# A two-layer graph attention kernel: from quads of shared groups to a projected table and sorted rows

## The chip, the cores and the metric

The kernel runs on all 8 cores of one Trainium2 chip, two dies of four cores. Each core computes 512 of the 4096 rows and exchanges nothing with the others. The metric is the device time of the slowest core, in microseconds (us).

## The reference

Two layers over 4096 nodes, width 512, 8 heads of 64. `adj` is 4096 x 4096 with a chance of 0.00195 for each entry, so a row has 8 neighbours on average.

```python
# layer 0 (graph attention)
h = relu(layernorm(x));  hp = einsum('nd,hdf->hnf', h, W)
f_src, f_dst = einsum('hnf,hf->hn', hp, a[:, :F]), einsum('hnf,hf->hn', hp, a[:, F:])
e = leaky_relu(f_src[:, :, None] + f_dst[:, None, :], 0.2)
att = softmax(where(adj > 0, e, -9e15))
x = x + elu(concat_heads(att @ hp))
# layer 1 (queries from the nodes, given keys x2 and values v)
q = relu(layernorm(x)) * 64**-0.5
x = x + concat_heads(softmax(where(adj > 0, q @ x2.T, -9e15)) @ v)
```

A row with no neighbour gets the mean over all nodes.

## The kernel before

Each core loads its 512 rows of `adj` in four tiles. ScalarE turns them into a mask (L962), VectorE finds the neighbours of each row (L579), and TensorE sorts the rows by degree with one-hot matmuls. The sorted rows are dealt into G = 36 groups of B = 16 rows, so that a group has at most 128 neighbours in all; a group's neighbours lie one a partition.

Layer 0 doesn't project the nodes. For each group GpSimd gathers 128 rows of `x` with an indirect DMA (L475), VectorE and ScalarE normalise them (L696, L1001), TensorE transposes them (L1192) and multiplies by the weights folded into the score vectors (`wrep`, L1285), which gives every neighbour's score against 16 rows x 8 heads. VectorE and ScalarE make the softmax (L726 to L740, L1021), TensorE transposes the weights back and sums the normalised rows (L1270). Only the sums are projected, one set of eight groups at a time (`project`, L1298).

Layer 1 gathers keys and values (L484), transposes the keys (L1192, copied by ScalarE at L953), scores them (L1345), and sums the values (L1325), with transposes before and after.

Four groups make a quad; nine quads go through all engines, layer 1 three quads behind layer 0 (`LAG = 3`). Each engine has its program written out in this order, and every hand-over is a semaphore. In between, the means for rows with no neighbour are made from all of `x` and `v`: SyncE loads chunks of two tiles, VectorE and ScalarE normalise (L808, L1089), GpSimd adds them up (L493, L497). GpSimd also issues every gather and every store (L501), in program order. After the sparse part stands a dense fallback that runs only if some row's degree or a group's size is over its cap.

Matmuls on fp32 appear as two records each, transposes as one.

## Time and profile before

| | us |
|---|---|
| median of 3 runs | 415.76 (413.89 to 420.59) |
| profiled execution, slowest core (core 3), span | 412.3 |
| spans of all cores in it | 378.7 to 412.3 |
| busy: PE, DVE, ACT, POOL | 228.6, 227.0, 209.2, 178.1 |
| DMA moved | 58.6 MB, 142 GB/s over the span |

The span runs from the first to the last instruction of a core. The page gives no other time of its own for the profiled execution; its span stands 3.5 us under the median of the runs. PE is TensorE, DVE VectorE, ACT ScalarE, POOL GpSimd and SP SyncE. "Idle before, releaser" names what an engine waited for; "issue" means that the profile shows nothing.

### The profile page before, as it was taken

How to read it: one execution, taken by the hardware profiler on the slowest of the kernel's cores; microseconds unless marked ns; L12 is line 12 of the kernel's file. 1: busy time of each engine (PE TensorE's matmuls, PEld its weight loads, DVE VectorE, ACT ScalarE, POOL GpSimd, SP SyncE). 2: the span in 40 equal slices, each digit the busy share in tenths (PEclk: the TensorE clock that was granted, in tenths of full speed). 3: DMA queues.
4: the chain of work that ended last, by engine and by line, in shares of the span. 5: the costliest groups of instructions: out<-in, count | busy, mean ns of one | idle time of the engine just before them, and what ended most of it. 6: DMA issues, size and time to landing. Idle time of an engine off the chain costs nothing.

```text
span 412.3 us, 6690 instructions; the slowest of 8 cores (378.7 to 412.3 us)
## 1 busy us (share of the span) xinstructions
PE 228.6 (55%) x1907; PEld 170.7 (41%) x1907; DVE 227.0 (55%) x582; ACT 209.2 (51%) x564; POOL 178.1 (43%) x148
## 2 busy tenths in 40 slices
PE   0000014311537585975968867678788799776600
PEld 0000013300227372944747546357565567544500
DVE  0389866400487586767656867468773524133420
ACT  1466921300256656685647886476864424446200
POOL 6403635775008384844644836656355402000010
PEclk9999999999976878789869989969989989669865
DMA  8999004899403627361575573764440601400000
GB/s 228 324 330 329 27 1 116 209 264 305 150 1 105 202 77 231 94 213 46 156 238 172 166 248 102 213 219 107 153 154 14 211 4 39 167 23 2 2 36 6
DMA packets 19002, 58.60 MB, mean 142 GB/s; under 512 B 1996, under 2 KB 1996, under 8 KB 18448
## 3 DMA queue, kind: packets, MB, share of 16 engines
q0 software_dynamic: 8864, 30.68, 23.6%
q1 hardware_dynamic: 10096, 27.44, 21.8%
q8 instruction: 17, 0.28, 0.3%
q14 instruction: 25, 0.20, 0.1%
HBM read 57.06 MB, written 1.31 MB: 142 GB/s over the span
## 4 chain that ended last, share of the span: by engine, by line
PE 33%; issue 19%; DVE 18%; ACT 15%; DMA 5%; another core or an unknown queue 4%; DVEq 1%; ACTq 0%; POOL 0%; SPq 0%; POOLq 0%
PE psum L1192 8%; PE psum L1270 7%; PE psum L1285 5%; DMA ring<-in_adj 4%; PE psum L1298 4%; PE psum L1345 2%; ACT p L1058 2%; ACT xa L1089 2%; ACT ring L1001 2%; DVE nm L747 2%; ACT kT L953 2%; DVE aggT L579 1%; PE psum L1373 1%; DVE hT L408 1%
## 5 line engine op out<-in xcount | busy, mean ns | idle before, releaser
L1192 PE MATMUL psum<-cst,ring 128*128 128x128 f32 x288 | 56.3, 340 | 44.2 <-issue 19.3
L493 POOL TENSOR_TENSOR x_sum<-x_sum,xa 128x1024 f32<-128x1024 f32 x16 | 37.7, 2354 | 81.4 <-ACT xa L1089 81.4
L1192 PEld LDWEIGHTS psum<-cst,ring 128*128 128x128 f32 x288 | 40.5, 174 | 58.4 <-issue 57.9
L484 POOL DMA_INDIRECT ring<-in_kv,idx x36 | 34.3, 953 | 45.3 <-PE psum L1325 31.8
L1270 PE MATMUL psum<-a,ring 128*128 128x128 f32 x288 | 40.9, 304 | 16.0 <-DVE a L715 9.3
L1270 PEld LDWEIGHTS psum<-a,ring 128*128 128x128 f32 x288 | 38.3, 215 | 18.9 <-issue 18.7
L475 POOL DMA_INDIRECT ring<-in_x,idx x36 | 34.9, 968 | 12.6 <-issue 8.1
L497 POOL TENSOR_TENSOR v_sum<-v_sum,va 128x1024 f32<-128x1024 f32 x16 | 37.8, 2360 | 0.0
L1285 PE MATMUL psum<-hT,wrep 128*128 128x512 f32 x72 | 34.2, 619 | 0.0
L408 DVE COPY hT<-psum 128x512 f32<-128x512 f32 x18 | 12.4, 690 | 33.6 <-issue 15.5
L953 ACT ACTIVATE kT<-psum 128x512 f32<-128x512 f32 x36 | 20.7, 595 | 17.2 <-PE psum L1192 12.1
L1089 ACT ACTIVATE xa<-xa,anb,arstd 128x512 f32<-128x512 f32 x32 | 24.3, 809 | 9.8 <-DVE anb L819 9.8
L1001 ACT ACTIVATE ring<-ring,nb,rstd 128x512 f32<-128x512 f32 x36 | 26.4, 803 | 3.6 <-DVE nb L708 2.9
L953 ACT ACTIVATE hT<-psum 128x512 f32<-128x512 f32 x18 | 10.9, 604 | 33.9 <-remote 30.1
L1201 PE MATMUL psum<-hot,bf_before 128*128 128x100 bf16 x1 | 0.2, 244 | 49.5 <-DVE hot L591 49.5
L953 ACT ACTIVATE aggT<-psum 128x512 f32<-128x512 f32 x36 | 20.9, 595 | 11.4 <-PE psum L1270 11.4
L962 ACT ACTIVATE ring<-ring 128x4096 bf16<-128x4096 int32 x4 | 14.5, 3617 | 19.3 <-DMA ring<-in_adj 19.3
L696 DVE BATCH_NORM_STATS2 st<-ring 128x6 f32<-128x512 f32 x36 | 22.4, 677 | 2.7 <-DMA ring<-in_x,idx 2.7
L501 POOL DMA_INDIRECT out<-y,row_out x5 | 5.0, 1010 | 43.1 <-DVE y L803 42.8
L579 DVE FIND_INDEX8 aggT<-ones,ring 128x8 uint32<-128x520 bf16 x32 | 22.0, 693 | 0.0
L1298 PE MATMUL psum<-aggT,w_sb 128*64 128x128 f32 x320 | 21.2, 292 | 1.5 <-issue 1.5
L808 DVE BATCH_NORM_STATS2 ast<-xa 128x6 f32<-128x512 f32 x32 | 20.5, 681 | 2.7 <-DMA xa<-in_x 2.7
(186 smaller groups left out, 507.3 us busy)
## 6 DMA issues: line engine op xcount, KB each, us to landing
ring<-in_adj SPq DMA_DIRECT2D x4, 2048.0 KB, 16.7
xa<-in_x SPq DMA_DIRECT2D x16, 512.0 KB, 3.8
va<-in_kv SPq DMA_DIRECT2D x16, 512.0 KB, 4.2
w_sb<-in_w SPq DMA_DIRECT2D x1, 1024.0 KB, 17.7
cst<-in_consts SPq DMA_DIRECT2D x1, 681.0 KB, 4.7
ring<-in_x,idx POOLq DMA_INDIRECT x36
ring<-in_kv,idx POOLq DMA_INDIRECT x36
v_sum<-in_a SPq DMA_DIRECT2D x1, 512.0 KB, 18.6
```

The costliest lines, as they stand in the source:

```text
L475: pool.indirect_dma_start(xr[:, q % RING, g, :], None, x, bass.IndirectOffsetOnAxis(at, 0)).then_inc(x_in[q % RING][g], 16)
L484: pool.indirect_dma_start(kvr[:, q % RING, g].rearrange("p k d -> p (k d)"), None, kv, bass.IndirectOffsetOnAxis(at, 0)).then_inc(kv_in[q ...
L493: pool.tensor_tensor(x_sum[:], x_sum[:], xa[:, c % 2], ALU.add).then_inc(x_added, 1)
L497: pool.tensor_tensor(v_sum[:], v_sum[:], va[:, c % 2], ALU.add).then_inc(v_added, 1)
L579: last = dve.max_index(nth[:, k % 2, s * TOP:(s + 1) * TOP], ones8[:], mask[:, k % 2, s, :])
L953: return act.activation(to, of, ACT.Copy)
L1001: act.activation(xr[:, q % RING, g, :], xr[:, q % RING, g, :], ACT.Relu, bias=nb[:, q % 2, g, :], scale=rstd[:, q % 2, g, :]).then_inc(h_d ...
L1089: last = act.activation(xa[:, c % 2, t, :], xa[:, c % 2, t, :], ACT.Relu, bias=anb[:, c % 2, t, :], scale=arstd[:, c % 2, t, :])
L1192: last = pe.transpose(bank[:, c * P:(c + 1) * P], of(c), ident)
L1270: last = pe.matmul(agg[n % 2][:, c * P:(c + 1) * P], xr[:, q % RING, g, c * P:(c + 1) * P], a0[:, g, :], start=True, stop=True)
L1285: last = pe.matmul(sc0, wrep[:, 1, c].rearrange("p b h -> p (b h)"), hT[:, c, :], start=False, stop=c == ND - 1)
L1298: last = pe.matmul(rowp[k * F:(k + 1) * F, pair * P:(pair + 1) * P], w_sb[:, c, h * F:(h + 1) * F], aggT[:, c, h, :], start=c == 0, stop=c ...
```

## The change

Layer 0 is turned round. Every core first projects all 4096 nodes and writes them to a table in DRAM (`tab`, 4096 x 528: 512 features, 8 scores as neighbour, 8 scores as source). Each of 32 node tiles is normalised by GpSimd (a subtraction and a product; the ReLU goes with the copy out of the transpose on ScalarE), transposed, and multiplied by `w_ext`, in two halves of 264 columns. SyncE loads the tiles in chunks of two, with the adjacency tiles between them, and stores the table in the same chunks. The mask, the neighbour search, the ranking and the sorting of rows run beside it; TensorE's part of them stands at tiles 22 and 25.

The 512 rows, sorted by degree, then lie one a partition in four tiles with 24, 11, 9 and 7 neighbour slots (`CAPS`). A slot is one indirect DMA of 128 rows, from the table or from keys and values; an unused slot has an index out of bounds and moves nothing. Scores are elementwise on VectorE: in layer 0 a sum of two gathered numbers a head, in layer 1 a product with the query and a reduction over 64 features (`score1`, `reduce1`). Weighing multiplies the gathered features by the weight of slot and head: VectorE takes the batches with an even number in one instruction each, ScalarE the odd ones with one instruction a head and slot. TensorE sums the slots with matmuls by the identity. No weight or key is transposed.

The tiles are taken in the order 9, 11, 24, 7 slots (k = 0 to 3). VectorE's program is: layer 0 of k=0 and k=1, layer 1 scores and weights of both, layer 0 of k=2 and k=3, layer 1 of k=2, layer 1 of k=3; `soften` is the shift by the maximum, `share` the reciprocal of the sum, `outputs0` and `residual0` the end of layer 0, `result` that of layer 1. ScalarE follows with the exponentials, its weights and the queries. The slots live in two rings of 28 and 24, and a gather waits until the sums of what lies in its place are done (`FREE0`, `FREE1`). The average of `v` is taken by TensorE from loads of SyncE that begin when the last tile is projected. The ordinary copies, memsets and index arithmetic are left out here.

```diff
+XBUFS = 8
...
+SUM_POOL = 11
+RANK_AT = 22
+SORT_AT = 25
...
+CAPS = (24, 11, 9, 7)
+TILES = (2, 1, 0, 3)
+BATCHES = {0: (4, 4, 4, 4, 4, 4), 1: (4, 4, 3), 2: (5, 4), 3: (4, 3)}
+RING0 = 28
+RING1 = 24
...
+    places, frees, at, owner = {}, {}, 0, {}
+    for k, b in ALL:
+        n = batches(k)[b]
+        if at + n > size:
+            at = 0
+        places[k, b] = at
+        frees[k, b] = 1 + max([owner.get(at + i, -1) for i in range(n)])
+        for i in range(n):
+            owner[at + i] = NTH[k, b]
+        at += n
+    return places, frees
...
+                    store_table(c)
+                sp.wait_ge(mm_done, NT)
+                for c in range(NCH):
                     if c >= 2:
+                        sp.wait_ge(v_summed, c - 1)
+                    sp.dma_start(vb[:, c % 2], v_t[:, c * CH:(c + 1) * CH, 1, :]).then_inc(v_in[c % 2], 16)
             @block.gpsimd
...
+                def normalise(c):
+                    pool.wait_ge(rstd_done, c + 1)
+                    for t in range(CH):
+                        m = c * CH + t
+                        last = pool.tensor_scalar(xb[:, c % XBUFS, t, :], xb[:, c % XBUFS, t, :], negm[:, m:m + 1],
+                                                  rstd[:, m:m + 1], ALU.add, ALU.mult)
+                    last.then_inc(norm_done, 1)
...
+                def gather_table(k, b):
+                    when(pool, summed0, FREE0[k, b])
+                    for n, s in enumerate(range(slots(k, b).start, slots(k, b).stop)):
+                        pool.indirect_dma_start(rows0(k, b)[:, n, :], None, tab,
+                                                bass.IndirectOffsetOnAxis(idx[:, TILES[k], s:s + 1], 0),
+                                                bounds_check=last_node, oob_is_err=False).then_inc(h_in[k, b], 16)
...
                 pool.wait_ge(rows_ready, 1)
+                gather_row(0)
+                pool.wait_ge(idx_ready, 1)
+                pool.wait_ge(cleared, 3)
+                gather_kv(0, 0)
+                normalise(NCH - 2)
+                gather_kv(0, 1)
+                normalise(NCH - 1)
+                gather_row(1)
+                for b in range(3):
+                    gather_kv(1, b)
+                gather_row(2)
+                gather_row(3)
+                gather_kv(2, 0)
+                for b in range(HBUFS):
+                    pool.wait_ge(tab_out[b], 16 * ((NCH - b + HBUFS - 1) // HBUFS))
+                pool.wait_ge(sum_pe, NCH - SUM_POOL)
+                gather_source(0)
                 for b in range(2):
+                    gather_table(0, b)
+                gather_source(1)
+                for b in range(3):
+                    gather_table(1, b)
+                gather_source(2)
+                for b in range(6):
+                    gather_table(2, b)
+                gather_source(3)
+                for b in range(1, 4):
+                    gather_kv(2, b)
+                for b in range(2):
+                    gather_table(3, b)
+                store(0)
+                gather_kv(2, 4)
+                gather_kv(2, 5)
+                store(1)
+                for b in range(2):
+                    gather_kv(3, b)
+                store(2)
+                store(3)
+                for b in range(2):
...
+                def score1(k, b):
+                    dve.wait_ge(query_done, k + 1)
+                    dve.wait_ge(kv_in[k, b], 16 * batches(k)[b])
+                    keys, n = rows1(k, b, 0), batches(k)[b]
+                    of = query[:, k % 2, :].rearrange("p (h f) -> p h f", h=H)[:, None]
+                    dve.tensor_tensor(keys, keys, of.to_broadcast((P, n, H, F)), ALU.mult).then_inc(product_done, 1)
...
+                         ).then_inc(hp_done, 1)
+                deviations(0)
+                deviations(1)
+                keep_hT(0)
+                halves = {0: (0, 0), 1: (0, 1), 4: (1, 0), 5: (1, 1), 8: (2, 0), 9: (2, 1), 12: (3, 0), 13: (3, 1)}
+                for m in range(NT):
+                    if m % CH == 0 and m // CH + 2 < NCH:
+                        deviations(m // CH + 2)
+                    if m + 1 < NT:
+                        keep_hT(m + 1)
+                    keep_hp(m)
+                    if m in halves:
+                        half_mask(*halves[m])
...
+                def weigh0(k):
+                    for b in range(len(batches(k))):
+                        if (k, b) in ON_ACT[0]:
+                            for n in range(batches(k)[b]):
+                                s = slots(k, b).start + n
+                                for h in range(H):
+                                    of = features0(k, b)[:, n, h, :]
+                                    last = act.activation(of, of, ACT.Copy, scale=e0[:, k % 2, s, h:h + 1])
+                            last.then_inc(weighted0[True], 1)
...
+                def project(m):
+                    pe.wait_ge(tr_read, m + 1)
+                    if m >= 2:
+                        pe.wait_ge(hp_done, m - 1)
+                    for half in range(2):
                         for c in range(ND):
+                            last = pe.matmul(hp[m % 2][:, half, :], hT[:, m % 2, c * P:(c + 1) * P],
+                                             w_ext[:, c, half * HALF:(half + 1) * HALF], start=c == 0,
+                                             stop=c == ND - 1)
+                    last.then_inc(mm_done, 1)
...
+                def average_v(chunks):
+                    for c in range(averaged[0], averaged[0] + chunks):
+                        pe.wait_ge(v_in[c % 2], 16 * (c // 2 + 1))
+                        if c == 0:
...
+                            last = pe.matmul(mean_v, share[:], vb[:, c % 2, t, :], start=c == 0 and t == 0,
+                                             stop=c == NCH - 1 and t == CH - 1)
+                        last.then_inc(v_summed, 1)
+                    averaged[0] += chunks
...
+                def sum0(k):
+                    for b in range(len(batches(k))):
+                        if b == 0 and k >= 2:
+                            pe.wait_ge(osum_done, k - 1)
+                        scalar = (k, b) in ON_ACT[0]
+                        pe.wait_ge(weighted0[scalar], count_on(0, scalar, k, b))
+                        for n in range(batches(k)[b]):
+                            last = pe.matmul(acc0[k % 2], ident, features0(k, b)[:, n],
+                                             start=b == 0 and n == 0,
+                                             stop=b == len(batches(k)) - 1 and n == batches(k)[b] - 1)
+                        last.then_inc(summed0, 1)
...
+                sum0(0)
+                sum0(1)
+                average_v(4)
+                sum1(0)
+                average_v(2)
+                sum1(1)
+                average_v(4)
+                sum0(2)
+                average_v(4)
+                sum0(3)
+                average_v(2)
+                sum1(2)
```

## Rows read from the trace of the kernel before

**Rows 1.** Spans and mean granted clock of two of the cores.

```profile
core 3: 412.3 us, clock 0.887
core 5: 378.7 us, clock 0.889
```

**Rows 2.** The page of core 3: the chain that ended last, by engine.

```profile
PE 33%; issue 19%; DVE 18%; ACT 15%; DMA 5%; another core or an unknown queue 4%; DVEq 1%; ACTq 0%; POOL 0%; SPq 0%; POOLq 0%
```

**Rows 3.** Stretches of core 3: engines' busy time, clock, DMA share, GB/s.

```profile
82.00:88.00 6.00, 1.09 (x4) 0.72 (x4) 0.00 (x0) 0.60 (x1) 4.65 (x6) 1.00 1.01 285
94.00:100.00 6.00, 1.08 (x4) 0.71 (x4) 0.42 (x1) 0.00 (x0) 4.47 (x5) 1.00 0.99 307
```

**Rows 4.** Timeline of core 3: start, duration, instruction, idle before it.

```profile
93.73 0.69 DVE L408 COPY hT<-psum 128x512 f32<-128x512 f32 x1 [15.46 <-issue]
...
104.00 0.60 ACT L953 ACTIVATE hT<-psum 128x512 f32<-128x512 f32 x1 [19.87 <-remote]
```

**Rows 5.** Timeline of core 3: first adjacency tile, and the four one-hots.

```profile
13.37 3.62 ACT L962 ACTIVATE ring<-ring 128x4096 bf16<-128x4096 int32 x1 [11.02 <-DMA ring<-in_adj]
...
52.90 3.48 DVE L609 TENSOR_SCALAR aggT<-cst,rank 128x640 bf16<-128x640 f32 x4
```

**Rows 6.** Groups by form on GpSimd: busy us, mean ns, idle before.

```profile
L493 POOL TENSOR_TENSOR x_sum<-x_sum,xa 128x1024 f32<-128x1024 f32 x16 | 37.7, 2354 | 81.4 <-ACT xa L1089 81.4
...
L442 POOL TENSOR_SCALAR other<-cst 128x128 bf16<-128x128 f32 x8 | 4.8, 602 | 2.7 <-DMA cst<-in_consts 2.7
```

**Rows 7.** Timeline of core 3, TensorE: matmuls of 512 columns, and transposes.

```profile
84.28 1.09 PE L1192 MATMUL psum<-cst,ring 128*128 128x128 f32 x4 [4.94 <-issue]
...
108.42 4.97 PE L1285 MATMUL psum<-hT,wrep 128*128 128x512 f32 x8
...
133.11 3.65 PE L1285 MATMUL psum<-hT,wrep 128*128 128x512 f32 x8
...
219.95 0.66 PE L1401 MATMUL psum<-cst,vo 128*128 128x128 f32 x4
```

**Rows 8.** Stretches of core 3, as in rows 3.

```profile
100.00:150.00 50.00, 27.90 (x124) 21.09 (x124) 32.38 (x81) 24.94 (x56) 16.80 (x10) 0.80 0.35 114
...
334.00:350.00 16.00, 15.84 (x204) 13.17 (x203) 6.25 (x13) 5.30 (x10) 2.35 (x3) 1.00 0.08 14
```

**Rows 9.** Groups by form on VectorE and ScalarE.

```profile
L1001 ACT ACTIVATE ring<-ring,nb,rstd 128x512 f32<-128x512 f32 x36 | 26.4, 803 | 3.6 <-DVE nb L708 2.9 <-issue 0.6
...
L970 ACT ACTIVATE x_sum<-x_sum 128x64 f32<-128x64 f32 x64 | 15.3, 240 | 1.6 <-POOL x_sum L453 1.6
...
L740 DVE TENSOR_TENSOR p<-p,rden 128x512 f32<-128x512 f32 x9 | 6.2, 692 | 0.9
...
L1078 ACT ACTIVATE em<-em 128x512 f32<-128x512 f32 x5 | 3.1, 630 | 0.5
```

**Rows 10.** Timeline of core 3: gathers, one beside a VectorE instruction.

```profile
67.45 0.98 DVE L639 TENSOR_TENSOR aggT<-ed,cst 128x800 f32<-128x800 f32 x1
67.83 1.43 POOL L475 DMA_INDIRECT ring<-in_x,idx  x1 [0.27 <-issue]
...
211.68 0.94 POOL L484 DMA_INDIRECT ring<-in_kv,idx  x1 [0.27 <-issue]
212.89 0.94 POOL L484 DMA_INDIRECT ring<-in_kv,idx  x1 [0.27 <-issue]
```

**Rows 11.** DMA issues to landing, us: core 5, then core 3.

```profile
ring<-in_kv,idx POOLq DMA_INDIRECT x36, 7.1
...
xs<-in_xo,row_in POOLq DMA_INDIRECT x5, 3.5
```

**Rows 12.** Timeline of core 3: the last store.

```profile
396.50 0.98 POOL L501 DMA_INDIRECT out<-y,row_out  x1 [1.75 <-DVE y L803]
```

More of the change, by code:

```diff
@@ new lines, in store @@
+                def store(k):
+                    pool.wait_ge(y_done, k + 1)
+                    t = TILES[k]
+                    pool.indirect_dma_start(out, bass.IndirectOffsetOnAxis(row_in[:, t:t + 1], 0), y[:, k % 2, :],
+                                            None).then_inc(y_out[k % 2], 16)
+                normalise(0)
+                normalise(1)
+                pool.memset(rest1[:, MASKW:], 0.0).then_inc(cleared, 1)
+                for c in range(NCH - 4):
+                    normalise(c + 2)
+                    if c < SUM_POOL:
+                        add_chunk(c)
@@ L568, in shortlist @@
                             yield dve.match_replace(dst[:, p, :], got, src[:, p, :], 0.0).then_inc(chain, 1)
+                for c in range(4):
+                    statistics(c)
                 dve.wait_ge(sets, 6)
+                ahead = 4
                 for k in range(RT + 1):
@@ new lines, in reduce1, with scores1 @@
+                def reduce1(k, b):
+                    dve.wait_ge(product_done, NTH[k, b] + 1)
+                    if k >= 2 and b == 0:
+                        when(dve, weighted1[True], count_on(1, True, k - 2, len(batches(k - 2)) - 1))
+                    dve.reduce_sum(e1[:, k % 2, slots(k, b), :], rows1(k, b, 0), AX.X).then_inc(scores_done, 1)
+                def scores1(k):
+                    last = len(batches(k)) - 1
+                    score1(k, 0)
+                    for b in range(last):
+                        score1(k, b + 1)
+                        reduce1(k, b)
+                    reduce1(k, last)
@@ L1062, in keep_o1T @@
-                def keep_o1T(q):
-                    s, half = set_of(q), slice((q % 2) * QG * B, (q % 2 + 1) * QG * B)
-                    act.wait_ge(tr_done["ot"], q + 1)
-                    if s and q % 2 == 0:
-                        act.wait_ge(tr_done["o1"], s)
-                    bank = tr[ORDER["ot", q] % 2].rearrange("p (g c b k) -> p g c b k", g=QG, c=ND, k=2)
-                    for k in range(2):
-                        part = slice(k * F, (k + 1) * F)
-                        last = copy(o1T[part, :, half].rearrange("p c (g b) -> p g c b", g=QG), bank[part, :, :, :, k])
-                    read(last, ("ot", q))
@@ L1377, in average_v @@
-                def average_v():
-                    pe.wait_ge(v_added, NCHUNK)
-                    pe.wait_ge(aggT_done[0], G // 2)
-                    for t in range(CH):
-                        last = pe.matmul(agg[0], share[:], v_sum[:, t, :], start=t == 0, stop=t == CH - 1)
-                    last.then_inc(mean_ps, 1)
-                def transpose_o0(s):
-                    pe.wait_ge(o0T_done, s + 1)
-                    transposes(("o0", s), lambda c: o0T[:, c * P:(c + 1) * P])
@@ new lines, in _ @@
+                pe.wait_ge(wa_kept, 1)
+                transposes(0)
+                for m in range(NT):
+                    if m + 1 < NT:
+                        transposes(m + 1)
+                    if m == RANK_AT:
+                        rank_rows()
+                    if m == SORT_AT:
+                        sort_rows()
+                    project(m)
+                    if m % CH == 0 and m // CH - 1 >= SUM_POOL:
+                        add_chunk(m // CH - 1)
+                count_spills()
@@ L1766, in _, with constants @@
                             attend(s1, u, lambda j: kvh[:, j, 1, :])
[L1769 removed]
+def constants(core):
     import numpy as np
     k = np.arange(P)
[L1773 removed]
     f = np.zeros((P, NCONST), np.float32)
```

1627 lines of the change are left out of this document (581 added, 1046 removed).

## The prediction

> **What bounds the kernel now.** I read the spans of all cores first: core 3 takes 412.3 us, core 5 only 378.7, with nearly the same mean clock [rows 1]. Then the chain of work that ended last: TensorE holds a third, waits without a visible cause 19%, VectorE 18%, ScalarE 15% [rows 2]. So no engine is full. The time is a relay through four engines: gather, transpose, score, transpose back, sum, project, for nine quads of groups. The stretches and the timeline then show what is special on the slow die. From 82 to 108 us the DMA engines are full at about 300 GB/s [rows 3], and meanwhile VectorE sits 15.5 us and ScalarE 19.9 us before a copy that needs neither data from DMA nor a free engine [rows 4]. Core 5 has no such gap. The reader is to see two parts in the 412: about 380 of relay and about 25 to 30 of standing still behind full DMA queues.
>
> **The change, part by part.** It replaces the relay by two stages with a table in DRAM between them, so I sum along one path and say at each joint which engine comes last. The reference inputs fit the slot caps: by each core's sorted degrees, the largest is at most 21 and those at ranks 128, 256 and 384 are 10, 8 and 6, against caps 24, 11, 9 and 7. So the dense fallback isn't entered.
>
> *Opening, to 30 us.* The adjacency of 2 MB behind 0.7 MB of constants landed at 13.4 us [rows 5]; 1.6 MB of constants and weights land by about 9. Sixteen transposes at the lower clock (0.27 us each, [rows 7]), the copies, 32 short matmul records for the score weights and three copies out bring ScalarE to its first deviations at about 20. GpSimd's memsets are over by then. Its normalise has no row: two inputs of 512 columns cost half of 2354 ns, 1.2 us, and 128 columns with one input cost 602 ns, 2.4 us if all of that grows with width [rows 6]. I take 1.0 us a tile (one input less than the first), 0.6 to 2.4. TensorE projects from 25 us, at first at the lower clock, and the first tile ends at 30.
>
> *Projection, to 170 us.* Eight records of 512 columns are four real matmuls of fp32 and take 3.65 us at the upper clock, 4.97 where it was still rising; four transposes take 0.66 against 1.09 [rows 7]. A tile has four transposes (0.43) and eight matmuls of 264 columns (16 records of 223 ns, 3.56): 4.0 us. 31 further tiles are 124 us. ScalarE has 0.5 + 0.6 of copies in it, VectorE its scans, GpSimd 2.0 + 2.4 per two tiles: covered. Uncovered are four chunk sums (2 x 0.85 each, 6.8), ranking and sorting (1.3), and two waits. At tile 22 ScalarE waits for statistics 13, which VectorE runs only after the ranking chain. The four one-hots took 3.48 at 640 columns [rows 5], about 2.8 at 512; with the rest it's some 9 us against 4 of cover: 5.5 lost. At tile 28 the normalise stands behind six gathers on GpSimd: 1.5 lost, 4 by the dear end. 30 + 124 + 6.8 + 1.3 + 7 = 169, call it 170. All this is at the upper clock. The densest stretch of before, 16 us with TensorE 99% busy, was granted 1.00; over 50 us the worst is 0.80, in a stretch with holes in TensorE's work [rows 8].
>
> *The joint, 176 us.* Slot indices are there at about 138. From then GpSimd issues 24 gathers of keys and values and 4 of rows; one every 1.21 us [rows 10], 34 us, and two normalises of 2: free at 176. The last piece of the table is sent at 171 and must land, 5 us: 176 as well. The two meet; a cheaper projection alone would gain nothing.
>
> *Second stage, 223 us.* Prices: VectorE 0.69 us for 512 columns of two inputs, of which 0.53 is width [rows 9], so 0.53 a slot and 0.16 an instruction for weighing, for the product and for its reduction. ScalarE's weighing is one instruction of 64 columns a head, eight a slot. Such a copy took 240 ns; two pointers raised a 512-column one from 630 to 803, so one costs 87; back to back an instruction hides 70 (26.4 us for 36 of 803) [rows 9]: 0.24 with some rounding down for the next. 12 slots are 96 of them, 22.5 us. A sum on TensorE is 0.85 a slot. A gather lands 5 us after issue, between 3.5 and 7.1 [rows 11]. Counted from 176:
> Tile k=0 (9 slots) has landed at 16, is softened at 18, weighed by ScalarE at 25.5 and summed on a cold TensorE at 31. k=1 (11 slots) is summed at 47.5, and VectorE has its output at 48. Scores of layer 1 cost 1.07 a slot: k=0 to 58.5, residual, k=1 to 75; weighing, softening to 80; then VectorE waits to 88 for ScalarE's four slots and TensorE. It starts on k=2 (24 slots) at 95 and on its weights at 98. VectorE is done with its half at 105, but TensorE stands in four chunks of the average of v, of which two must still be loaded (9 us), to 111, and then sums 24 slots, 20.5: 131.5. Output, residual and softening of k=3 to 138; its sum stands behind four more chunks: 149. Scores of 24 slots take 27, to 176; residual and softening to 181. ScalarE weighs 12 slots to 203. In that time the keys of k=3 can't be fetched before the first sum of k=2 frees their slots (189), so they land at 201, are scored at 207, weighed and summed at 220, written at 221.5, and the store is issued by 223. Here GpSimd has 86 issues, 104 us: covered.
>
> *End.* From the last store's issue (396.5 + 1.0) to the end of the span were 14.8 us [rows 12]; that block is unchanged. 176 + 223 + 15 = 414. The median of the runs stood 3.5 us above the span of before, so 417, against 415.8: no change. The 25 to 30 us of the old gap are gone in this sum, and about 30 us of waits that didn't exist have come.
>
> **Two places where a page and a row differ.** In rows: TensorE is granted 1.00 in a full stretch of 16 us [rows 8]. The Trainium skill (TensorE: Matmul & The Clock Gate, in Seeing it yourself) has a rule against this change: once three cores of a die run dense matmuls the die goes to 13/16 of its clock and stays there while the load lasts. By the row the stage is 145 us long, by the rule's 13/16, an estimate, 124 becomes 153. That no stretch here is as long as the new stage is why I keep it as a rival. Second, in rows: a gather's issue of 0.95 us took 1.43 where a VectorE instruction with two SBUF inputs ran 0.98 us beside it [rows 10]. The skill (SBUF — State Buffer, Who interferes with whom) says that such an instruction and a GpSimd one that reads SBUF exclude each other. The trace agrees in that pair. Weighing and products are such instructions, up to 2.8 us long; by the rule the 27 later gathers of keys would take some 2 us instead of 1.21. They have 15 us of room before k=2's scores, so by either the sum is nearly the same.
>
> **Rivals.**
> (a) *Faster, about 396.* The stage's waits are shorter than I make them: TensorE isn't cold at the three restarts (2.5 each), ScalarE's copies come every 0.17 us, not 0.24, which takes 7 off the second of its 12-slot blocks and 2 off the last, and the ranking wait is hidden by VectorE being early, which brings the slot indices forward too (5): 21 off 417. For it: 64-column copies with a read of the accumulator between them came at 0.24 a pair. Against it: the pointer's 87 ns stands in rows.
> (b) *Slower, about 442: the projection is held below the upper clock.* At the 0.80 of the 50 us stretch [rows 8] its 124 + 7 us become 164, 33 longer. GpSimd's gathers then no longer set the joint, which takes back 6 to 9. Slower by over 2% begins at a granted clock of about 0.9: 131 / 0.9 is 15 more, less the 6 to 9. For it: eight cores in one long dense stage, which before hasn't. Against it: rows 8.
> (c) *Slower, about 432: the gap of before comes back.* From 138 to 185 the keys (11 MB), stores and rows ask for over 300 GB/s, as from 82 to 108. If engines stand again for 15 to 20 us, or the last stores land that much later, all is added at the joint. For it: four cores of one die had it. Against it: in this stretch each engine issues few instructions.
> (d) The change does what it says only if the table is read after it is written; the waits on all three store semaphores are there, so this has no share.
>
> **Chances.** My sum 0.36 (it spreads from 405 to 426), (a) 0.32, (b) 0.16, (c) 0.13, anything else 0.03. A measurement here can tell about 2% (8.3 us) from no change. Faster than 407.5: most of (a) and the low edge of the sum, 0.36. Within 2%: 0.32. Slower than 424: (b), (c), the upper edge, 0.32. The sum's own range is 405 to 426; with both sides most of the rivals are needed, and the price of normalise and of landing adds 5 on either side of them: 386 to 443.
>
> **What would show it.** Right: TensorE near 95% busy from 30 to 170 us with about 4.0 us a tile at clock 1.00; a hole of some 5 us at tile 22; GpSimd's first table gather at 176; VectorE idle around 80 to 88 and 107 to 130; ScalarE the last before the final sums; keys of k=3 issued only after k=2's first sum. Wrong: a granted clock near 0.8 in the projection; a normalise of over 2 us; gathers of over 1.5 us; a stretch from 140 to 180 in which all engines stand while DMA is full; or a joint more than 8 us from 176.

## The result: 458.6 us, slower, and the profile after

The changed kernel takes 458.64 us (median of 5 runs, 453.93 to 461.71) against 415.76 (5 runs, 413.89 to 420.59) of the kernel before on the same chip: a ratio of 1.10, interval 1.0733 to 1.1266. The forecast was 417.0, range 386 to 443. An execution counts as slow when one die is over 1% behind the other at a lower clock, or when it is over 1.5% above the fastest of its kernel; ratios use the other executions alone (here 458.64 and 453.93), medians and ranges use all. "A core stands" below means that some of its engines start no instruction although the data and buffers they need are there; "the joint" is the first gather from the table.

The page's first line, and the spans of four cores after; they answer to [rows 1].

```profile
span 457.0 us, 3984 instructions; the slowest of 8 cores (433.9 to 457.0 us)
...
core 0: 435.2 us, clock 0.843
core 1: 457.0 us, clock 0.846
...
core 3: 454.8 us, clock 0.820
...
core 5: 434.7 us, clock 0.851
```

Before, the four cores of one die took 402 to 412 us and those of the other about 380; now two cores take 455 to 457 and six take 434 to 438. So the cores that did not stand before are 55 us slower: the change costs more than the headline, which compares a standing core with a standing core. The clock isn't what sets core 1 apart: it has 0.846 where core 0, 22 us shorter, has 0.843.

The groups of the page of core 1 give the prices (busy, mean ns, idle before):

```profile
L993 PE MATMUL psum<-w_buf,ring 128*128 128x264 f32 x512 | 125.1, 398 | 10.6 <-ACT ring L855 6.3
...
L446 POOL DMA_INDIRECT ring<-in_kv,idx x51 | 55.9, 1097 | 115.9 <-PE psum L1082 103.0
...
L895 ACT ACTIVATE ring<-ring,e 128x64 f32<-128x64 f32 x184 | 45.3, 333 | 4.9 <-issue 4.6
...
L412 POOL TENSOR_SCALAR ring<-ring,negm,rstd 128x512 f32<-128x512 f32 x32 | 24.3, 766 | 20.3 <-ACT rstd L849 20.2
```

Stretches of core 1, columns as in [rows 3] (busy us of TensorE, its weight loads, VectorE, ScalarE and GpSimd, then clock, DMA share, GB/s): the middle of the projection, and 10 us shortly before its end.

```profile
60.00:110.00 50.00, 50.00 (x252) 42.88 (x251) 33.31 (x100) 24.69 (x48) 24.95 (x19) 1.00 0.50 135
...
170.00:180.00 10.00, 4.76 (x17) 2.76 (x15) 0.00 (x0) 0.60 (x1) 5.70 (x6) 0.97 1.00 306
```

The projection is as dense as forecast, at clock 1.00. Then TensorE falls to half and ScalarE to one instruction, while GpSimd gathers and DMA is full. (VectorE's 0.00 says nothing: it has had no work since 141 us.) The timeline of core 1, tile 22 first, then the way to the joint:

```profile
123.41 0.30 ACT L848 ACTIVATE lnv<-mv,eps_c 128x2 f32<-128x2 f32 x1 [7.00 <-DVE negm L536]
...
124.79 5.46 PE L993 MATMUL psum<-w_buf,ring 128*128 128x264 f32 x16 [4.46 <-ACT ring L855]
```

```profile
171.61 0.60 ACT L855 ACTIVATE ring<-psum 128x512 f32<-128x512 f32 x1 [3.11 <-remote]
181.22 1.11 ACT L823 ACTIVATE ring<-psum 128x528 f32<-128x528 f32 x2 [9.01 <-remote]
...
175.84 0.38 PE L993 MATMUL psum<-w_buf,ring 128*128 128x264 f32 x1 [0.47 <-issue]
177.30 0.38 PE L993 MATMUL psum<-w_buf,ring 128*128 128x264 f32 x1 [1.08 <-issue]
...
155.93 0.99 POOL L446 DMA_INDIRECT ring<-in_kv,idx  x1 [0.27 <-issue]
...
176.06 0.99 POOL L446 DMA_INDIRECT ring<-in_kv,idx  x1 [0.27 <-issue]
190.49 0.96 POOL L431 DMA_INDIRECT fs<-tab,row_fs  x1 [13.44 <-DMA tab<-ring]
```

From 154.7 to 177.1 GpSimd issues 18 gathers with nothing between them. Near their end TensorE gets one matmul every 1.45 us, and ScalarE waits 9 us before a copy whose matmuls ended at 167.8; both go on in full about 4 us after the last gather. On core 0 ScalarE stands 12.2 us and goes on 1.3 us after it. The last pieces of the table leave that much later, and the joint comes at 190.5 instead of 176. The joint of core 0, and that of core 5, on the die that doesn't stand, with its output of k=2 and its last store:

```profile
188.81 0.96 POOL L431 DMA_INDIRECT fs<-tab,row_fs  x1 [11.33 <-DMA tab<-ring]
```

```profile
179.55 0.96 POOL L431 DMA_INDIRECT fs<-tab,row_fs  x1 [4.65 <-DMA tab<-ring]
320.86 0.69 DVE L677 TENSOR_TENSOR work<-psum,rden 128x512 f32<-128x512 f32 x1 [29.02 <-PE psum L1070]
416.47 1.00 POOL L453 DMA_INDIRECT out<-sum_buf,row_in  x1 [11.15 <-DVE sum_buf L762]
```

The second place, on cores 1 and 3 alone (core 1; then the same work on core 0):

```profile
230.65 0.35 ACT L895 ACTIVATE ring<-ring,e 128x64 f32<-128x64 f32 x1 [0.38 <-issue]
...
234.35 0.35 ACT L895 ACTIVATE ring<-ring,e 128x64 f32<-128x64 f32 x1 [1.12 <-issue]
...
246.82 0.20 ACT L908 ACTIVATE rrstd<-rlnv 128x1 f32<-128x1 f32 x1 [8.51 <-remote]
...
244.69 7.70 PE L1070 MATMUL psum<-ring,cst 128*128 128x512 f32 x14 [13.01 <-remote]
...
249.02 0.21 DVE L699 TENSOR_SCALAR rnb<-rmv,rrstd 128x1 f32<-128x1 f32 x1 [18.65 <-remote]
...
247.39 1.00 POOL L437 DMA_INDIRECT ring<-tab,idx  x1 [0.27 <-issue]
```

```profile
222.98 7.73 ACT L895 ACTIVATE ring<-ring,e 128x64 f32<-128x64 f32 x32
...
383.00 1.01 POOL L446 DMA_INDIRECT ring<-in_kv,idx  x1 [59.60 <-PE psum L1082]
...
392.80 3.98 DVE L707 TENSOR_TENSOR ring<-ring,work 128x2048 f32<-128x2048 f32 x2 [10.94 <-issue]
...
417.15 1.00 POOL L453 DMA_INDIRECT out<-sum_buf,row_in  x1 [10.98 <-DVE sum_buf L762]
```

Core 0 weighs a tile at 0.24 us an instruction; on core 1 the last eight come 0.73 to 1.47 apart, and then TensorE, ScalarE and VectorE stop, all while GpSimd's gathers run without a break from 190.5 to 248.4, 1.27 us apart where the others stand. Two things speak against a simple rule. TensorE and ScalarE go on at 244.7 and 246.8, before that stream ends. And cores 0 and 2, of the same die, issue as unbroken a stream there and don't stand.

The last three rows are core 0's end: GpSimd waits 59.6 us, until the large tile's first sum, before it issues the keys of the last tile, and VectorE waits 10.9 us for them, both as forecast. Core 0 reached the joint 9.3 us later than core 5 and issues its last store only 0.7 us later. What the standing cost at the joint was thus taken back: TensorE and VectorE were waiting later for other things, among them pieces of v (9.9 us of TensorE on core 5, 8.1 on core 0).

### The profile page after: what moved, and what is told of

The parts are those of the page before. It is cut to its first block, busy times and chain, and to the rows that moved or that the text cites. A ratio compares the mean times of both kernels' runs of the same rounds, so it can differ in the third digit from the quotient of the medians.

```text
span 457.0 us, 3984 instructions; the slowest of 8 cores (433.9 to 457.0 us)
## 1 busy us (share of the span) xinstructions
PE 293.1 (64%) x1000; PEld 185.2 (41%) x1000; DVE 197.1 (43%) x362; ACT 163.6 (36%) x516; POOL 185.2 (41%) x168
## 4 chain that ended last, share of the span: by engine, by line
PE 43%; issue 15%; DVE 14%; another core or an unknown queue 9%; DMA 6%; POOL 4%; ACT 3%; DVEq 1%; ACTq 0%; SPq 0%; POOLq 0%
PE psum L993 23%; PE psum L1082 8%; PE psum L1070 5%; PE psum L983 3%; DVE ring L707 3%; POOL ring L446 2%; DVE ring L745 2%; DVE e L713 2%; DMA w_buf<-in_w 2%; DMA tab<-ring 2%; PE psum L974 2%; ACT ring L895 1%; PE psum L1058 1%; DMA ring<-tab,idx 1%
## 5 line engine op out<-in xcount | busy, mean ns | idle before, releaser
L993 PE MATMUL psum<-w_buf,ring 128*128 128x264 f32 x512 | 125.1, 398 | 10.6 <-ACT ring L855 6.3
L993 PEld LDWEIGHTS psum<-w_buf,ring 128*128 128x128 f32 x512 | 98.1, 197 | 28.1 <-issue 12.3
L1082 PE MATMUL psum<-ring,cst 128*128 128x512 f32 x102 | 51.8, 669 | 59.8 <-DVE ring L745 59.3
L1070 PE MATMUL psum<-ring,cst 128*128 128x512 f32 x102 | 51.4, 663 | 41.0 <-DVE ring L669 20.8
L437 POOL DMA_INDIRECT ring<-tab,idx x51 | 54.9, 1076 | 20.9 <-issue 13.2
L1082 PEld LDWEIGHTS psum<-ring,cst 128*128 128x128 f32 x102 | 21.4, 215 | 90.2 <-issue 90.2
L1070 PEld LDWEIGHTS psum<-ring,cst 128*128 128x128 f32 x102 | 21.5, 216 | 70.5 <-issue 70.3
L895 ACT ACTIVATE ring<-ring,e 128x64 f32<-128x64 f32 x184 | 45.3, 333 | 4.9 <-issue 4.6
L930 ACT ACTIVATE ring<-ring,e 128x64 f32<-128x64 f32 x184 | 44.4, 334 | 0.4
L1058 PE MATMUL psum<-w_buf,share 128*128 128x512 f32 x64 | 31.6, 634 | 14.0 <-DMA w_buf<-in_kv 14.0
L707 DVE TENSOR_TENSOR ring<-ring,work 128x2048 f32<-128x2048 f32 (+2 forms) x13 | 28.8, 2244 | 12.0 <-DMA ring<-in_kv,idx 11.3
L412 POOL TENSOR_SCALAR ring<-ring,negm,rstd 128x512 f32<-128x512 f32 x32 | 24.3, 766 | 20.3 <-ACT rstd L849 20.2
L713 DVE TENSOR_REDUCE e<-ring 128x32 f32<-128x2048 f32 (+2 forms) x13 | 28.7, 2236 | 0.0
L983 PE MATMUL psum<-cst,ring 128*128 128x128 f32 x128 | 20.0, 283 | 4.8 <-POOL ring L412 4.8
```

Of the source, the lines that this page charges most:

```text
L437: pool.indirect_dma_start(rows0(k, b)[:, n, :], None, tab, bass.IndirectOffsetOnAxis(idx[:, TILES[k], s:s + 1], 0), bounds_check=last_node ...
L707: dve.tensor_tensor(keys, keys, of.to_broadcast((P, n, H, F)), ALU.mult).then_inc(product_done, 1)
L713: dve.reduce_sum(e1[:, k % 2, slots(k, b), :], rows1(k, b, 0), AX.X).then_inc(scores_done, 1)
L895: last = act.activation(of, of, ACT.Copy, scale=e0[:, k % 2, s, h:h + 1])
L930: last = act.activation(of, of, ACT.Copy, scale=e1[:, k % 2, s, h:h + 1])
L983: last = pe.transpose(tr[m % 2][:, c * P:(c + 1) * P], xb[:, (m // CH) % XBUFS, m % CH, c * P:(c + 1) * P], ident)
```

## The experiments

Each run shares its runs of the kernel before (medians 415.2 to 416.8) with the others of its call. The runs of this section used four chips, and on each the cores that stand belong to one die, not always the same: cores 0 to 3 in the first four runs below, in the every-third and every-second runs and in the shifted one, cores 4 to 7 in the others. The changed kernel was not run again beside them.

**Bytes or gathers?** Keys and values ahead of the joint are gathered from row 0 only where the index allows, so almost nothing moves:

```
-  bounds_check=last_node
+  bounds_check=first_node if NTH[k, b] < 6 else last_node
```

So layer 1's scores of these slots are left out.

> The 24 gathers of keys and values ahead of the joint are issued as before but move almost nothing (every index above 0 is out of bounds), so layer 1's scores of these slots are left out. Theory A (the full DMA queues starve the engines of instructions while the last tiles are projected, and hold back the last store): GpSimd's issues are the same, but TensorE loses its trickle at 171 to 181 us and the first table gather starts at 176 to 179 instead of 190; the whole is 11 to 14 us shorter, 444 to 447 against 458.6. Rival (the joint is late by GpSimd's own work, or by the store's way to DRAM): the first table gather stays at 187 to 190 and the time within 3 us of 458. The gap of cores 1 and 3 at 230 to 249 isn't touched by either.

Measured: 457.26 us. A stretch and ScalarE of core 0:

```profile
170.00:180.00 10.00, 3.52 (x17) 2.76 (x15) 0.00 (x0) 0.57 (x1) 6.37 (x7) 0.81 0.22 53
```

```profile
179.43 0.61 ACT L824 ACTIVATE ring<-psum 128x528 f32<-128x528 f32 x1 [11.44 <-remote]
```

DMA is 22% busy and ScalarE stands 11.4 us all the same; first table gather at 186 to 188 on this die, for 188 to 190. On core 5 of the other die it came at 176.1 instead of 179.6: there full queues were the only delay. So full queues cost the joint some 1 to 5 us, and fall as the cause of the standing.

**Without these gathers.** All 24 after the first table gathers (in short):

```
-  gather_kv(0, 0); gather_kv(0, 1); gather_kv(1, 0..2); gather_kv(2, 0)   # ahead of the joint
+  gather_kv(0, 0..1); gather_kv(1, 0..2)       # after gather_table(1, 0..2)
+  gather_kv(2, 0)                              # after gather_source(3)
```

> All keys and values are gathered after the joint: those of k=0 and k=1 between the table gathers of k=1 and of k=2, those of k=2 after the table's. Theory A: the joint moves from 190 to about 177, since neither the queues nor GpSimd hold it, and VectorE meets its keys in time (k=0 landed 45 us after the joint, needed at 49; k=1 at 59, needed at 60): 12 us less, about 446. If the gap of cores 1 and 3 comes from traffic after the joint it stays or grows, as 40 per cent more is moved there. Rival (GpSimd's order binds): what is saved ahead of the joint is paid back after it, since 86 issues become 110 at 1.27 us: k=2's table rows come later than VectorE wants them, and the time stays within 4 us of 458.

Measured: 481.44 us (470.46 to 506.03), but the first table gather at 171 to 176 on every core. The standing of the second place grew with the longer stream: in the profiled run (474.37) TensorE of core 1 starts nothing for 33.0 us. The standing at the joint went, and the other cost more.

**ScalarE's part, and v.** Layer 0 weighed on VectorE alone (`ON_ACT[0] = set()`); and v loaded 64 columns wide (its average is then of stale columns).

> VectorE weighs all slots of layer 0, ScalarE none: 184 instructions of 64 columns are gone from ScalarE, six of up to 2048 are added to VectorE. Theory B (on cores 1 and 3 ScalarE and TensorE get their instructions slowly while table rows and v are being moved, whatever the engine's program): the gap stays, perhaps at another place, and the spread between cores 1 and 3 and the others stays near 20 us. Rival B2 (ScalarE's many short instructions outrun their supply): the gap goes, and all cores end within 5 us of each other. On the undisturbed cores: k=0 gains 3 us, k=1 3, k=2 nothing, as TensorE's sum is the bound there; some 5 us in all.

> The 16 loads of v carry 64 of their 512 columns, so the rest of the average of v is left out; sums and instructions are the same. Theory B (traffic after the joint slows the instruction supply on cores 1 and 3): the loads' 8 MB are gone from there, the gap of 20 us shrinks or goes. Rival B2: it stays. The waits of TensorE for the chunks of v (14 us in all, most of it covered) go: 3 to 5 us less on every core.

Measured: 445.66 and 457.46 us. Without the 184 instructions the second standing is gone (spans 431 to 443), the first is not (joint at 187 to 189). With fewer bytes of v cores 1 and 3 still end 13 us and more behind cores 0 and 2 in the profiled run (448.41), and 19 to 24 in two of the other three, so bytes of v are not its cause. The other die took 429 to 431 there, some 5 us less than with all of v.

**How long the stream is, or whether it breaks.** Four runs: 15 of the gathers late; GpSimd waiting for ScalarE's weighing of k=1 (the edit below); all 24 late with layer 0 on VectorE; 15 late with that wait.

```
   for b in range(3): gather_table(1, b)
+  pool.wait_ge(weighted0[True], count_on(0, True, 1, len(batches(1)) - 1))
```

> Of the 28 gathers ahead of the first table gather, the 15 of the 11-slot tile and of the 24-slot tile are issued after the table gathers; GpSimd's stream before the joint ends at about 157 us instead of 177. Theory G (instructions reach ScalarE and TensorE late on die 0 while GpSimd issues gathers without a pause, whatever bytes these move): ScalarE has no wait from outside at 162 to 181, the first table gather is at 174 to 177 on all cores, and since the stream after it is longer and still unbroken, the standing of cores 1 and 3 stays: 445 to 465, other cores 423 to 432. Rival P (the standing belongs to this place of the program, gathers or not): first table gather at 187 to 190 on die 0.

> GpSimd waits, after the table gathers of the second tile, until ScalarE has weighed that tile's slots; the same gathers otherwise. Theory G: the standing of cores 1 and 3 around 230 to 250 us goes away as the stream has a pause where ScalarE works, the first table gather stays at 187 to 190; the gathers of the 24-slot tile still land before VectorE needs them: 434 to 441. Rival (the standing has nothing to do with GpSimd's stream): cores 1 and 3 stay 18 to 22 us behind, 452 to 462.

> Both edits together: all 24 gathers of keys and values after the first table gathers, and layer 0 weighed on VectorE alone (184 ScalarE instructions fewer). Theory G: first table gather at 171 to 176 on all cores and no standing on cores 1 and 3, as ScalarE has little to load: 422 to 432. Rival (the long stream then starves whichever engine is next, VectorE and TensorE): cores 1 and 3 at 440 to 475.

> The 15 gathers after the joint as in the first of this set, with GpSimd's wait for ScalarE's weighing of the second tile ahead of them. Theory G: first table gather at 174 to 177, no standing on cores 1 and 3: 420 to 429. Rival P: 434 to 441 with the first table gather at 187 to 190. Rival that GpSimd's stream plays no part: 440 to 460.

Measured: 464.47 (459.71 to 481.87); 444.41 (ratio 1.0731, interval 1.0615 to 1.0846); 444.27 (1.0701, 1.066 to 1.0742); 445.6 (1.0767, 1.0642 to 1.0892). The first table gather came at 171 to 179 on all cores in the three with late gathers, as theory G has it, and the pause ended the second standing (spans 428 to 442) without touching the first (joint at 185 to 190 on the die that stands). But the last two missed by 12 and 17 us. In the last, TensorE of core 5 stood in the sum of k=2 instead, matmuls 2.9 us apart at 322 to 325, under another unbroken stream; that is 5 us of it. Both forecasts also counted the joint's gain in full. The runs say otherwise: with the second standing gone it is 444 to 446 us whether the joint still stands (444.41, and 445.66 with layer 0 on VectorE) or not (444.27).

**Short breaks.** The changed kernel, with two memsets on GpSimd after every fourth gather of the table or of keys and values (cut):

```
+  if gathers[0] % 4 == 0:
+      for _ in range(2):
+          pool.memset(const("iota"), 0.0).then_inc(air, 1)
```

> The changed kernel with two short GpSimd memsets (512 columns, about 0.5 us each) after every fourth gather, otherwise the same. Theory G1 (instructions are held back only while gathers follow each other without a break): no wait of ScalarE from outside at 162 to 181, the stream ahead of the joint ends at about 184 us and sets it (first table gather at 184 to 188 on all cores), no core stands at 230 to 250: 434 to 443. Theory G2 (each gather holds them back, breaks of 1 us don't help): ScalarE waits 9 us and more on one die ahead of the joint, first table gather at 190 or later there, and one or two cores stand 10 to 20 us later on: 450 to 466.

Measured: 444.12 us, spans 436 to 443 on all eight cores, first table gather at 182 to 186. On this chip cores 4 to 7 are the die that stands (403 to 415 us against 381 to 385 in a run of the kernel before). Timeline of core 5:

```profile
174.91 0.61 ACT L837 ACTIVATE ring<-psum 128x528 f32<-128x528 f32 x1 [4.55 <-issue]
...
172.22 0.99 POOL L459 DMA_INDIRECT ring<-in_kv,idx  x1 [0.27 <-issue]
173.21 1.18 POOL L418 MEMSET cst<- 128x512 f32 x2
174.56 0.97 POOL L438 DMA_INDIRECT xs<-in_xo,row_in  x1 [0.16 <-issue]
...
223.00 7.73 ACT L909 ACTIVATE ring<-ring,e 128x64 f32<-128x64 f32 x32
```

The same gathers with 1.2 us of other work after every four: ScalarE has its last copy at 174.9 instead of 181, right behind its matmuls, and its k=1 weighing in 7.7 us. GpSimd, longer now, sets the joint. The memsets also spread the gathers, 1.53 us apart in the mean for 1.26, so this run doesn't tell a break from a lower rate.

**Does it explain the kernel before?** Further rows of core 3 before, beside [rows 4]:

```profile
65.27 0.95 POOL L475 DMA_INDIRECT ring<-in_x,idx  x1 [3.78 <-DVE idx L655]
...
98.61 0.94 POOL L484 DMA_INDIRECT ring<-in_kv,idx  x1 [0.27 <-issue]
124.95 2.34 POOL L493 TENSOR_TENSOR x_sum<-x_sum,xa 128x1024 f32<-128x1024 f32 x1 [25.40 <-ACT xa L1089]
```

The only unbroken stream there ends at 99.6; ScalarE, stopped at 84, goes on at 104. On core 5 the same stream, 65.1 to 99.7, holds nothing. Later the gathers of core 3 come four at a time, and no engine waits over 5 us without a releaser. Three runs put memsets into the kernel before: two after every fourth gather (rows not counted), one after every third, one after every second of all.

> The kernel before the change, with two memsets of 512 columns on GpSimd after every fourth gather. Its first gathers follow each other without a break from 65 to 99 us, and on one die ScalarE stood from 84 to 104. Theory G1 (the standing comes from gathers without a break): it goes away, the span falls from 412 to 385 to 397, and the core of the other die stays at about 380: 388 to 400 us. Rival (the gap of before is full DMA queues, as the prediction took it): 411 to 418.

> The kernel before the change with one memset of 512 columns (0.54 us) after every third gather, the gathers of rows counted too. In the earlier run with two memsets after every fourth gather of nodes or keys, seven gathers still followed each other at 90 to 98 us and ScalarE stood 9.7 us there. Theory G1: with never more than three in a row nothing stands; the disturbed die falls to the 380 to 392 of the other: 384 to 396 us. Rival (one memset is too short a break here): 402 to 416.

> The same with a memset after every second gather. If breaks end the standing and cost only GpSimd's time: within 3 us of the run with every third, 384 to 398. If the standing is rather a matter of how many gathers are issued in the stretch, not of breaks: both alike near 404.

Measured: 404.05; 406.43 (ratio 0.9787, interval 0.9673 to 0.9902); 401.14 us (396.51 to 403.97; before 415.19). All faster: their longest run is 409.75, the shortest of the kernel before 413.78; whether the every-third run gains over 2% its interval leaves open. None reaches the 384 of a die that doesn't stand: in the last two the standing die's cores still take 386 to 405 against 381 to 387 of the other. ScalarE of core 3 in the every-third run:

```profile
91.72 0.60 ACT L969 ACTIVATE hT<-psum 128x512 f32<-128x512 f32 x1 [8.96 <-remote]
```

On three of its cores ScalarE waits 7.5 to 9.0 us in one piece, though never more than three gathers follow each other. So an unbroken stream isn't needed for it: in this stretch breaks shorten the standing and don't end it. 0.54 us after two gathers does more than after three, but also spreads the gathers further. The 401 is the best of all versions.

**A place in the program, or the stream?** 64 one-column copies more on ScalarE in the opening:

```
+  for n in range(64): copy(spare[:, n:n + 1], eps_c[:])
```

> The changed kernel with 64 copies of one column more on ScalarE in the opening, where it waits for weights. Theory F (the standing is ScalarE loading its next block of instructions, whose place in the program is fixed): 64 instructions of shift move the standing by some 5 tiles of the projection or by half a weighing block, so ahead of the joint it changes its place or goes away, and so do the waits of one or two cores at 230 to 250. Theory G alone (whatever ScalarE is to do next is held while gathers follow each other, wherever it stands in its program): the wait from outside at 162 to 181 on one die and that at 230 to 250 stay where they are, 452 to 464.

Measured: 457.47 us (455.05 to 486.9); first standing where it was (core 1):

```profile
169.38 0.60 ACT L858 ACTIVATE ring<-psum 128x512 f32<-128x512 f32 x1 [2.42 <-remote]
179.71 1.11 ACT L823 ACTIVATE ring<-psum 128x528 f32<-128x528 f32 x2 [9.73 <-remote]
```

The second didn't stay: on core 1 ScalarE already falls to 0.74 us and more an instruction at 212, in the weighing of k=0, and again at 234. But it did the same with empty gathers (the first run), where nothing was shifted. And the changed kernel's core 1 shows no packet of an instruction queue between 208 and 262 us, while its engines stop and go on again. So a wait for the next block of instructions is unlikely at either place; what is held seems to be whatever the engine is to start.

**How far the change could go.** The 24-slot tile last (`TILES = (2, 1, 3, 0)`, ring of 32 rows, the 15 gathers late, the pause in, some steps of the other engines in another order), as it is and with two memsets every eight gathers; then without the pause, with breaks every four and ScalarE weighing only four of its slots (`b == 1`), two memsets or one; and the late 15 gathers with breaks, in the old order of tiles.

> The 24-slot tile goes last instead of the 7-slot one, with a ring of 32 rows so that its rows are gathered early; GpSimd's gathers of keys and values after the joint and its pause as in the run before, TensorE's averages of v in another order. First table gather at 174 to 178; TensorE, VectorE and ScalarE no longer wait for keys of a last tile that can only be fetched when the large one is summed: the second stage takes 204 to 212 us instead of 230, so 398 to 410 where nothing stands. Theory G: on one die an engine still stands 10 to 16 us where it must load instructions while GpSimd gathers on: 408 to 424 for the slowest core.

> The run before with two short GpSimd memsets after every eighth gather. Theory G1: no core stands, 400 to 412, below the run before if that one has a standing die. Theory G2: as the run before plus up to 8 us for the later gathers, 414 to 430.

> The 24-slot tile last, GpSimd's pause out and two memsets after every fourth gather in, and ScalarE weighs only one batch of four slots of the 24-slot tile, VectorE the other 20. Where ScalarE's 96 instructions (23 us) ended last ahead of each sum of this tile, TensorE's 24 matmuls (20.4) now do: 8 us less in layer 0 and 8 in layer 1 against the 240 from the first table gather to the end that an undisturbed core took with ScalarE's half: 176 + 224 = 400, range 394 to 410. Theory G2 (memsets don't help): one die 10 to 20 us longer.

> The same with one memset after every fourth gather instead of two (a break of about 0.6 us instead of 1.2). If 0.6 us is enough: 2 to 6 us less than the run before, 392 to 406. If not: one die stands 10 us or more, 405 to 430.

> The changed kernel with its 15 gathers for the second and third tile after the joint and two memsets after every fourth gather, nothing else. Theory G1: both of the losses that the prediction did not have are gone, first table gather at 174 to 178 on all cores and no standing in the second stage: 426 to 436, some 25 below the changed kernel, and near the prediction's 417 plus the second stage's 7 and the breaks. Rival: 440 to 460.

Measured: 435.31 (425.43 to 487.14), 435.28, 423.28, 417.97 (415.38 to 419.83) and 442.61 us. All took more than forecast. In the first two a core still stood in the profiled run (450 and 448 against 417 to 431), but the three runs of the first without such a core, 425.43 to 426.82, also lie above its 398 to 410. In the next two the breaks' own time was left out of the sum. Halving it gave 5.3 us back, so by an estimate from these two runs it is some 11 of the 23 us that the first of them lay above 400; the rest is open. The end of the first (core 2), then of the fourth (core 3):

```profile
365.01 23.01 ACT L930 ACTIVATE ring<-ring,e 128x64 f32<-128x64 f32 x96
...
372.90 23.05 PE L1083 MATMUL psum<-ring,cst 128*128 128x512 f32 x46 [3.25 <-ACT ring L930]
```

```profile
358.66 7.79 ACT L943 ACTIVATE ring<-ring,e 128x64 f32<-128x64 f32 x32
...
366.60 21.42 PE L1096 MATMUL psum<-ring,cst 128*128 128x512 f32 x46 [3.30 <-ACT ring L943]
```

TensorE ends 7.9 us after ScalarE in the first, 21.6 in the fourth: the bound has gone to the 24 sums, as forecast. With one short break after four gathers no core lags (spans 407 to 413), and the change only draws level with the kernel before (415.46), which still has its standing die. The last run says once more that the two losses don't add: the joint came at 176 to 181, no core stood as before, yet it took 442.61, close to 7 us above its forecast range and 2 us below the runs whose joint still stood. Breaks lengthen GpSimd, and TensorE waits 8.5 us for a piece of v at 297 on core 1.

## Why the prediction was wrong, step by step

*Projection:* right in the main. A tile takes 4.00 us where nothing waits, as summed, and TensorE of core 5 ends its last at 169.3 for 170. It was busy 50.0 of 50 us from 60 to 110 on all cores at once, and the granted clock was 1.00 there, so rival (b) didn't come. The stretch from 150 to 160, full too, had 0.90 on core 1 and 1.00 on core 5. The 13/16 of the Trainium skill (TensorE: Matmul & The Clock Gate, Seeing it yourself) was not seen here. The wait at tile 22 is 4.5 us plus TensorE's slow restart (5.46 for 3.73), for 5.5.

*Joint:* failed. 176 became 190.5 on core 1. The gathers end at 177.1, for 176. The other leg, the last piece of the table, was taken as unhindered; it left at 182.8 for 171, and landed in 7.7 us, not 5. Some 4 us of the 14.5 came on every core (179.6 to 181.8 on the die that doesn't stand), and on core 5 full queues account for them, which is rival (c) in small. The other 10 or so are the standing beside the gathers. I had priced such a loss only as rival (c), at 0.13, and there from full DMA queues; it holds engines that "issue few instructions" too. And (c) adds it in full, while core 0 shows that at the end almost nothing is left of it.

*Second stage:* failed twice. First, no case of mine had a standing there: counted from the joint, core 1 took 249.5 and core 0, which did not stand, 229.3, so 20.2 on core 1, and nearly as much on core 3. Second, the sum was too short also where nothing stands: on core 5, which met the joint at 179.6, the stage took 237.9 for 223. The sum of k=0 was done at 35.2 for 31, that of k=1 at 51.4 for 47.5, that of k=2 at 140.7 for 131.5, the scores of k=2 at 186.7 for 176. So the table's rows came later than priced, and between the sums of k=1 and k=2 another 5 us went, while TensorE waits for pieces of v; narrow v took some 5 us off the die that doesn't stand. Of rival (a) nothing came. Single prices held: 333 ns and 0.24 apart on ScalarE, 1.27 for a gather's 1.21; normalise was cheaper, 0.766 for 1.0.

*End.* 17.0 us after the last store for 14.8; around the span 1.6 for 3.5.

The sum on core 1, unrounded, is 417.3 + 14.5 + 26.5 + 2.2 - 1.9 = 458.6, as measured. That is arithmetic along one core. By core 5 (434.7 for 413.8) some 21 us of the miss are sizes that every core shows: 3.6 at the joint, 14.9 in the second stage, 2.4 at the end. The other 22 are the second standing. The first, by core 0 and by the runs above, costs next to nothing in the end.

*Gathers beside VectorE.* On core 1 the gather at 206.88 took 2.60 us beside the weighing at 205.79, which has two SBUF inputs. The Trainium skill (SBUF — State Buffer, Who interferes with whom) says that such an instruction contends with a GpSimd one that reads SBUF, and the trace agrees. But few gathers were so long: the mean is 1.08 to 1.10.

*The old gap.* I wrote that it is gone in this sum. The rows that would have told me were in the profile: gathers from 65 to 99 without a break, ScalarE free 4.4 us after the last. I read the DMA column beside the gap and not what GpSimd did, and so took a companion for the cause. That bytes aren't the cause was tested in the changed kernel only; for the kernel before, the three runs with memsets speak for it.

Settled by runs: the standing goes with GpSimd issuing gathers closely one after another; it follows neither their bytes nor, at the joint, the engine's place in its program; other work between the gathers shortens or ends it. Not settled: whether the breaks or the lower rate of gathers does that. Neither alone fits all runs: one memset after four gathers was enough in the changed kernel with the large tile last, and one after three was not in the kernel before. Open too: what is held, why one die, and why only some of its cores at the second place.

One rival no run touches. On the die that stands the profile lacks part of the records of semaphore updates by DMAs: 1606 to 2029 on cores 0 to 3 of the changed kernel against 2688 or 2689 on each of cores 4 to 7, and 1156 to 1340 against 1924 to 1936 in the kernel before. With the breaks it was 2214 to 2501. Lost records may be a companion of the standing, or recording them may be what holds the engines; every span here comes from a recorded run. They also make the releaser in a row ("remote", "issue") less sure on that die.

## What to carry to other kernels

Read GpSimd's line beside any wait that lacks a releaser. Where gathers run one after another for long (here 22, 34 and 58 us) beside engines with work to start, put a short GpSimd instruction in after every few, and time it: here it gave some 14 us to one kernel and 9 to 14 to the other for a few lines. When one die is slower, compare the cores that aren't: they tell what a change is worth without that trouble, here 55 us and not 43. And before you price a delay at a joint, ask what the path waits for after it: here 9 us at the joint became 0.7 at the end.

## What was not expected of the hardware

- With gathers that move almost nothing (53 GB/s in all, DMA 22% busy) ScalarE stands 11.4 us; with full gathers and 1.2 us of memset after every four it doesn't stand there at all.
- The held engines don't all stop at once: ScalarE first goes from 0.24 to 0.73 and 1.47 us an instruction, TensorE to one matmul in 1.45 us.
- They can go on before the gathers end (244.7 and 246.8 for 248.4) or after (up to 4.4 us), and an equal stream on other cores of the die, or on the other die, holds nothing.
- VectorE stood in the kernel before (15.5 us, [rows 4]); in the changed kernel, in few long instructions, it mostly waits for the others (18.65 us, of which all but 2 for ScalarE).
